# Identity transposes on TensorE in the last body of a four-layer graph network, and two banks instead of three for its second stream

### What is the reference?

```python
x = _layernorm(x + _L0_gnn_ref(x, adj, L0_gnn_W, L0_gnn_a), axis=-1)
x = _layernorm(x + _L1_gnn_ref(x, adj, L1_gnn_W_heads, L1_gnn_a_heads, L1_gnn_W_out, L1_gnn_a_out, L1_gnn_w1, L1_gnn_b1, L1_gnn_w2, L1_gnn_b2, L1_gnn_ln_gamma, L1_gnn_ln_beta), axis=-1)
x = _layernorm(x + _L2_gnn_ref(x, adj, L2_gnn_W, L2_gnn_b), axis=-1)
x = _layernorm(x + _L3_gnn_ref(x, adj, L3_gnn_W, L3_gnn_a_src, L3_gnn_a_dst), axis=-1)
...
# L1, behind the output attention
ffn = jnp.maximum(out @ w1 + b1, 0.0) @ w2 + b2
y = ffn + out
return (y - mu) / jnp.sqrt(var + LN_EPS) * ln_gamma + ln_beta
...
# L2
mi = jnp.einsum('bkd,od->bko', x, Wi)
mj = jnp.einsum('bkd,od->bko', x, Wj)
out = deg[None, :, None] * (mi + b) + jnp.einsum('ij,bjo->bio', a, mj)
...
# L3
Wh = jnp.einsum('bnd,de->bne', x, W)
logits = e_src[:, :, None] + e_dst[:, None, :]
logits = jnp.where(logits >= 0, logits, NEG_SLOPE * logits)
...
attn = jax.nn.softmax(logits, axis=-1)
out = jnp.einsum('bnm,bmd->bnd', attn, Wh)
```

### Which lines change?

In the last body TensorE gets nine runs of transposes of the identity matrix, 14, 9, 20, 100, 10, 8, 38, 11 and 26 of them, each run placed ahead of a step of the second stream. They write to the second A bank, which nothing reads any more. Their wait is on a count that VectorE has reached before the last body. Stream B no longer uses that bank: it takes the B bank and the first A bank in turn, and a step waits until VectorE has read the step two before it.

```diff
...
@@ -276,7 +276,7 @@
 
             if kind(n) != "end":
                 return B_bank
-            return (B_bank, A_bank[0], A_bank[1])[PE_B.steps["end"].index(step) % 3]
+            return (B_bank, A_bank[0])[PE_B.steps["end"].index(step) % 2]
 
         def a_bank_of(n, step):
             return A_bank[PE_A.steps[kind(n)].index(step) % 2]
@@ -866,7 +866,7 @@
             def free_b(n, step):
 
                 steps = PE_B.steps[kind(n)]
-                m, banks = steps.index(step), 3 if kind(n) == "end" else 1
+                m, banks = steps.index(step), 2 if kind(n) == "end" else 1
                 if m >= banks:
                     pe.wait_ge(dve_b, DVE_B.at(n, steps[m - banks]))
                 elif m:
@@ -896,6 +896,12 @@
                     mm = rows_times(dst[:, i % 2 * D:(i % 2 + 1) * D], left, nk, right, i)
                 mm.then_inc(done, 1)
 
+
+            def keep_busy(n, count):
+
+                pe.wait_ge(dve_a, DVE_A.before(n))
+                for m in range(count):
+                    pe.transpose(A_bank[1][:, m % NI * P:(m % NI + 1) * P], ident[:, :], ident[:, :])
 
             def x1_turn(n, c):
                 pe.wait_ge(dve_a, DVE_A.at(n - 1, "ln0_out"))
...
                     f_rows("H1", n)
+                if k == "end":
+                    keep_busy(n, 14)
                 if b:
                     out_turn(n, 0)
...
                     turn("H0", n, 2)
+                if k == "end":
+                    keep_busy(n, 9)
                 if b:
                     hidden(n, 0)
...
                     weighted("H0", n, 3)
+                if k == "end":
+                    keep_busy(n, 20)
                 if b:
                     ffn_out(n, 0)
...
                     turn("H2", n, 2)
+                if k == "end":
+                    keep_busy(n, 100)
                 if b:
                     x2_turn(n, 0)
...
                     v_first(n, 0)
+                if k == "end":
+                    keep_busy(n, 10)
                 if b:
                     message(n, "mi", 0)
...
                     weighted("H2", n, 3)
+                if k == "end":
+                    keep_busy(n, 8)
                 if b:
                     neighbours(n, 0)
...
                     weighted("H3", n, 3)
+                if k == "end":
+                    keep_busy(n, 38)
                 if b:
                     x3_turn(n, 0)
...
                     weighted("L0", n, 1)
+                if k == "end":
+                    keep_busy(n, 11)
                 if b:
                     v_last(n, 0)
...
                     v_out(n, 3)
+                if k == "end":
+                    keep_busy(n, 26)
                 if b:
                     turn("L3", n, 0)
```

### What did one profiled run look like?

One profiled execution on the slowest core, in us unless ns is written; L12 is line 12 of the kernel. 1 busy time (PEld: TensorE's weight loads), 2 busy tenths in 40 slices (PEclk: granted clock), 3 DMA queues, 4 the chain that ended last, 5 costly groups with the idle time before them and its releaser, 6 DMA issues.

```text
span 1957.6 us, 39348 instructions
## 1 busy us (share of the span) xinstructions
PE 1768.4 (90%) x14232; PEld 1691.5 (86%) x14232; DVE 1534.8 (78%) x4714; ACT 1396.6 (71%) x3123; POOL 287.5 (15%) x187
## 2 busy tenths in 40 slices
PE   2688999999999999999999999999999999999855
PEld 2588989999898989989898998989899898988745
DVE  7576878887887888788787888878788878878634
ACT  2496868686886868688686868778686867868512
POOL 2001202021120201111020201112020111202020
PEclk9899999999999999999999999999999999999967
DMA  4000000000000000000000000000000000000000
GB/s 150 11 2 12 2 23 1 2 23 2 23 1 23 1 3 21 1 23 2 22 2 23 1 2 23 1 23 1 23 1 1 23 1 23 1 12 1 1 12 11
DMA packets 22637, 26.11 MB, mean 13 GB/s; under 512 B 1072, under 2 KB 21424, under 8 KB 22320
## 3 DMA queue, kind: packets, MB, share of 16 engines
q1 hardware_dynamic: 22448, 23.60, 4.0%
HBM read 15.21 MB, written 8.39 MB: 12 GB/s over the span
## 4 chain that ended last, share of the span: by engine, by line
PE 66%; DVE 19%; issue 7%; ACT 6%; POOL 1%; DMA 0%; SPq 0%; POOLq 0%; DVEq 0%; ACTq 0%
PE bank L775 47%; PE bank L819 6%; PE bank L880 5%; PE bank L965 3%; DVE bn_b L1372 3%; DVE PT_low L1270 3%; DVE work L1394 3%; PE bank L844 2%; ACT PT_high L470 1%; PE bank L809 1%; ACT GP L462 1%; DVE VH_low L1294 1%; DVE deg_b L1187 1%; POOL rstd_b L366 1%; DVE hT_low L1294 1%
## 5 line engine op out<-in xcount | busy, mean ns | idle before, releaser
L775 PE MATMUL bank<-VH_high,PT_high 128*128 128x256 f32 x1280 | 378.0, 295 | 29.9 <-DVE PT_low L1270 28.7
L462 ACT ACTIVATE GP<-GP,shift 128x512 f32<-128x512 f32 x448 | 326.8, 731 | 45.0 <-DVE shift L1254 45.0
L775 PE MATMUL bank<-VH_low,PT_high 128*128 128x256 f32 x1280 | 358.5, 280 | 0.0
L775 PE MATMUL bank<-VH_high,PT_low 128*128 128x256 f32 x1280 | 358.2, 280 | 0.0
L1270 DVE TENSOR_TENSOR PT_low<-bank,PT_high 128x512 fp32r<-128x512 f32 x448 | 306.1, 683 | 63.8 <-ACT PT_high L470 62.7
L1243 DVE CUSTOM_DVE_ANT_0 GP<-bank,mask 128x512 f32<-128x512 f32 x448 | 298.2, 685 | 32.8 <-issue 31.4
L470 ACT ACTIVATE PT_high<-bank 128x512 fp32r<-128x512 f32 x448 | 271.0, 609 | 73.4 <-PE bank L819 34.9
L819 PE MATMUL bank<-ident,GP 128*128 128x128 f32 x1792 | 267.6, 279 | 43.7 <-ACT GP L462 42.4
L775 PEld LDWEIGHTS bank<-VH_high,PT_high 128*128 128x128 f32 x1280 | 242.1, 189 | 38.2 <-DVE PT_low L1270 34.6
L819 PEld LDWEIGHTS bank<-ident,GP 128*128 128x128 f32 x1792 | 206.0, 143 | 58.7 <-ACT GP L462 55.0
L775 PEld LDWEIGHTS bank<-VH_low,PT_high 128*128 128x128 f32 x1280 | 242.6, 190 | 0.6
(11 more groups left out here) (160 smaller groups left out, 4815.1 us busy)
## 6 DMA issues: line engine op xcount, KB each, us to landing
work<-in_x SPq DMA_DIRECT2D x16, 512.0 KB, 4.8
out_x<-work SPq DMA_DIRECT2D x16, 512.0 KB, 3.2
work<-in_adj SPq DMA_DIRECT2D x1, 1024.0 KB, 5.7
GP<-in_L_gnn_W_heads SPq DMA_DIRECT2D x2, 512.0 KB, 7.2
work<-in_L_gnn_a_heads SPq DMA_DIRECT2D x1, 1024.0 KB, 9.7
GP<-in_L_gnn_W_out SPq DMA_DIRECT2D x1, 1024.0 KB, 11.5
work<-in_L_gnn_W SPq DMA_DIRECT2D x1, 512.0 KB, 12.4
work<-in_L_gnn_w SPq DMA_DIRECT2D x2, 256.0 KB, 9.1
```

The lines of the kernel that those rows point to most:

```text
L462: act.activation(S[:, i, :], S[:, i, :], ACT.Exp, bias=shift[:, s, i:i + 1], accum_out=row_sum[:, s, i:i + 1]).then_inc(p_ready, 1)
L775: mm = pe.matmul(dst, left(a), right(b), start=first and m == 0, stop=last and m == 2)
```

### How long did it take before?

| what | us |
|---|---|
| median of three runs | 1959.14 |
| lowest, highest | 1954.82, 1959.29 |
| profiled execution | 1959.36 |
| its span | 1957.6 |
| TensorE busy in the span | 1768.4 (90%) |
| VectorE busy in the span | 1534.8 (78%) |
| ScalarE busy in the span | 1396.6 (71%) |
| from 1857 to 1950: TensorE busy, of 93 us | 54.13 |

### What was expected?

Bound: the last body's one chain through four engines, with TensorE at half clock after idle gaps. Savings on transposes, matmuls, V3 tiles and weighted sums total 10.5 us, less 1.5, giving 1950.2 us, between 1946.5 and 1957.0.

### Faster or slower?

Change in run time: -0.37%.

| | before | after |
|---|---|---|
| median of seven runs, us | 1959.14 | 1950.14 |
| lowest to highest, us | 1954.44 to 1960.32 | 1946.96 to 1954.57 |
| span of the profiled execution, us | 1957.6 | 1948.4 |

The ratio of after to before is 0.9963, with a 95% interval of 0.9949 to 0.9978: 7.2 us faster, between 4.3 and 10.0. The medians differ by 9.0 us and the two profiled spans by 9.2.

The account below looks back on a forecast made before the run.

Parts of the forecast that it names:

- The bound: Last body: one chain through TensorE, ScalarE, VectorE and GpSimd; TensorE idles up to 13.67 us, then works at half clock.
- That identity transposes hold the clock up: Last body's gaps: 236 identity transposes, about 0.13 us each, fill most of each gap, so the work behind runs faster.
- the slower outcome: Last body: 236 transposes at half clock, about 0.24 us each, end late; about 1973 us; chance of slower 0.06.
- a late run or a spell of half clock: Last body: 1.5 us taken off the 10.5 us sum for a short run ending late or remaining half clock.
- data transposes, three groups: Second stream's chain, last body: three groups of eight transposes lose about 0.75 us each, 2.3 in all.
- the twelve wide matmuls: Last body: the twelve wide matmuls save about 1.6 of 4.69 us.
- 24 ffn matmuls: Last body: 24 matmuls go from 4.38 to 3.0 us at full clock.
- 36 matmuls of mi and mj: Last body: 36 matmuls go from 6.90 to about 4.5 us at full clock.
- V3 tiles (x and W of L3), less the bank's cost: Last body, L3: V3 tiles save 1.2 us and give back about 0.4 with two banks.
- weighted sums of L3: Last body, behind the last run of identity transposes: weighted sums save about 2 us.
- The banks: V3 tiles, last body: two banks cost about 0.4 us, since the third tile waits for the first to be read.

### Why was the prediction right, and by which steps?

**The outcome and its main cause.** The change made the kernel faster by 0.37% (ratio 0.9963, 0.9949 to 0.9978), from 1959.14 to 1950.14 us; the prediction was 1950.2 us. The cause is TensorE's clock in the last body. Behind its first gap that body had a mean granted clock of 0.71 before and 0.97 after, and took 76.40 us before and 67.13 after, with the same work on the other three engines. When all 236 identity transposes were taken out and the two banks left, the kernel took 1958.8 us beside 1958.16 (ratio 1.000, 0.999 to 1.001), and the clock in the body was 0.69.

**The bound.** The prediction said that the last body is one chain through four engines, that TensorE idles between its pieces, and that it then works each piece at half clock. This held. The gaps stayed as they were (13.67 and 13.71 us, 5.43 and 5.44 us), so everything gained was gained in TensorE's own pieces. Half clock was the state at the start of a piece and not of the whole of it: in the kernel before, the second half of the 24 ffn matmuls already ran at full clock, and so did both neighbour sums, which gained nothing (5.48 and 5.46 us from the start of the first to the end of the second).

**That identity transposes hold the clock up.** The prediction took this for granted in its sum, and named its failure as the strongest way to a slower kernel, 1973 us. It held: in 11.08 us of nothing but such transposes each took 0.111 us (the prediction had 0.13), and the eight data transposes 2.79 us behind them took 1.09 us instead of 1.97. The Trainium skill, TensorE: Matmul & The Clock Gate, Part 4: PE-mode transpose, says of the full clock that it "doesn't engage" for transposes, as they do not count as busy in the same way; by that rule the slower outcome would have come. Here the measurement decides against it: with 120 of them in the longest gap the granted clock stayed at 1.00 over the gap and over the rest of the body, and with that run left out it fell to 0.50 and the data transposes behind the gap took 1.97 us. The price of the slower outcome was added up too low: 100 transposes at the prediction's 0.24 us end 10.3 us after a gap of 13.67 us, not 9, which would have made it about 1974 us. The ten that ran at half clock took 2.07 to 2.34 us, so 0.21 to 0.23 us each.

**The terms of the sum.** The prediction had 10.5 us of saving and took off 1.5 for a late run or a spell of half clock.

| term | predicted | measured |
|---|---|---|
| data transposes, three groups | 2.3 | 2.1 (0.68, 0.73, 0.71) |
| the twelve wide matmuls | 1.6 | 1.6 |
| 24 ffn matmuls | 1.4 | 1.25 |
| 36 matmuls of mi and mj | 2.4 | 1.5 |
| V3 tiles (x and W of L3), less the bank's cost | 0.8 | 0.8 |
| weighted sums of L3 | about 2 | 2.05 |
| sum | 10.5 | 9.3 |

The measured terms are differences of starts and ends in the two timelines; a group of transposes counts from its start to the start of the product behind it. One was clearly too large, the 36 matmuls of mi and mj, and for one reason: behind the 2.79 us that the run of 100 leaves idle, the clock in that execution was 0.50 from about 1899.5 to 1902.8 us, and the first matmuls of mi took 0.41 us each instead of 0.28. The run of 10 ahead of them took 2.07 us instead of 1.25 but held nothing up: mi started 2.66 us after the data transposes in this execution and 2.67 us after them where no clock was lost. The 1.5 us taken off the sum were for a late run or a spell of half clock; no run came late, the spell came and cost some 0.85 us, and 1.2 us in all were used. In a second execution of the same code the spell was not there (from the x2 transposes to the end of the second neighbour sum 14.09 instead of 14.93 us), and one at the weighted sums of L3 was (from the first transposes of L3 to the last matmul 10.65 instead of 9.60 us), so that the body came to 67.34 us, nearly the same.

**The banks.** The prediction charged 0.4 us to the two banks, at the V3 tiles. With three banks kept and the identity written elsewhere, the stretch from the x3 transposes to the first transposes of L3 took 11.09 instead of 11.70 us: the cost is 0.61 us. The term came out right all the same, as the clock there gave 0.2 us more than the 1.2 put down.

**What the total hides.** The predicted and the measured median agree to 0.1 us, which is luck: the interval of the gain is 4.3 to 10.0 us, seven executions of the change lie up to 7.6 us apart, and the start of the last body alone moved by 3 us between profiles.

**What stays open.** What makes the clock fall behind one remainder of idle time and not behind another. 2.8 us left idle lost it in one execution of the change and kept it in the next. Filling the longest gap with 120 instead of 100 gave the shortest body, 66.22 us with the clock at 1.00 throughout, but one profile can't tell that from luck. It is open too what each short run is worth: without the run of 100 the stretch from the x2 transposes to the end of the second neighbour sum was still 1.3 us shorter than before (15.84 and 17.16 us), and the only new work between those transposes and mi is the run of 10, which was never left out alone. A kernel with three banks and 120 at once wasn't tried; from the two stretches it would be about 65.6 us, an estimate (66.22 less 0.61).

### What carries over to other kernels?

Where a tail is one chain through several engines, read the granted clock of TensorE stretch by stretch: a tail at 0.71 with gaps set by other engines can give back most of the difference if the gaps are filled with throwaway transposes (here 9.3 of 76.4 us, for no change on the other engines). Size each run from its gap and the full-clock time of one (0.111 us here), since a run that falls into half clock grows to nearly twice its length and can land on the chain: with the run of 100 left out, the run of 10 took 2.34 us instead of 1.25, and the work behind it started 0.36 us later than with nothing in its way. Fill nearly all of the gap: half the counts kept 4.8 of the 9.3 us. Write the throwaway results to a bank that nobody needs; giving up one that is needed cost 0.61 us.

### What did the runs show of the hardware that was not expected?

**The clock falls after the idle time, in the middle of work.** With half the counts the ffn matmuls began at full clock behind 1.81 us of idle time (0.39 us for the first, 0.28 for the next) and went over to half 0.8 us later (0.41 us each), for 3.2 us, though TensorE had been busy all the while. So the first matmul behind a gap doesn't tell whether the gap was harmless.

**The clock of the first stretch of a profile can be wrong.** Eight transposes took 1.97 us at 31 us in the kernel before, which is half clock by every other row, and the profile gives 1.00 there; in the kernel after they took the same 1.97 us and it gives 0.50. The two rows, of before and after:

```profile
30.00:40.00 10.00, 1.97 (x8) 1.57 (x8) 10.00 (x56) 1.19 (x2) 0.00 (x0) 1.00 0.00 1
```

```profile
30.00:40.00 10.00, 1.97 (x8) 1.57 (x8) 10.00 (x55) 1.19 (x2) 0.00 (x0) 0.50 0.00 0
```

This is why the mean clock of the whole execution was 0.978 before and 0.975 after, lower in the kernel that is faster for its higher clock: the profile of before gives 1.00 for all of the first 60 us. The durations of like instructions are the surer sign.
